# Token scales stored as rows of 512 B, and token rows transposed by DMA from SBUF to SBUF instead of on TensorE

**Profile.** One profiled execution on the slowest core, in us unless ns is written; L12 is line 12 of the kernel. 1 busy time (PEld: TensorE's weight loads), 2 busy tenths in 40 slices (PEclk: granted clock), 3 DMA queues, 4 the chain that ended last, 5 costly groups with the idle time before them and its releaser, 6 DMA issues.

```text
span 3228.1 us, 47328 instructions; the slowest of 8 cores (3185.1 to 3228.1 us)
## 1 busy us (share of the span) xinstructions
PE 2888.3 (89%) x15204; PEld 1438.9 (45%) x15204; DVE 2221.4 (69%) x2814; ACT 1607.1 (50%) x2005; POOL 811.6 (25%) x1231
## 2 busy tenths in 40 slices
PE   5678877887788779978999999999999999999997
PEld 2444444444444445433444444444444444444443
DVE  0434556634346554499888888988888898888880
ACT  2344333344433323255566556656665665656563
POOL 0000000000001000013344434434443443344331
PEclk9889999998899889999999999999999999999999
DMA  7699799998979998334564665556466656646556
GB/s 133 91 146 141 110 124 161 138 141 112 145 119 143 111 146 92 61 72 118 149 168 154 167 170 151 169 155 173 147 169 167 161 162 161 176 142 166 154 146 171
DMA packets 250244, 458.44 MB, mean 142 GB/s; under 512 B 91008, under 2 KB 95360, under 8 KB 241808
## 3 DMA queue, kind: packets, MB, share of 16 engines
q1 hardware_dynamic: 235520, 415.56, 61.6%
q0 software_dynamic: 14480, 39.85, 7.2%
HBM read 352.52 MB, written 92.31 MB: 138 GB/s over the span
## 4 chain that ended last, share of the span: by engine, by line
PE 62%; DMA 18%; DVE 9%; issue 6%; ACT 3%; POOL 0%; SPq 0%; DVEq 0%; another core or an unknown queue 0%; ACTq 0%; POOLq 0%
PE ps L695 23%; PE ps L660 21%; DMA stage<-w1t 9%; DMA stage<-w2t 8%; PE ps L630 5%; PE ps L615 4%; PE ps L538 4%; PE ps L558 3%; DVE HI L922 2%; DMA WkS<-wk 1%; DVE H L887 1%; DVE H L881 1%; DVE hs L864 1%; PE ps L547 1%; ACT ob L1068 1%
## 5 line engine op out<-in xcount | busy, mean ns | idle before, releaser
L660 PE MATMUL ps<-XQ,w1r 128*128 128x512 bf16 x4096 | 931.7, 381 | 23.4 <-DVE hs L864 21.3
L695 PE MATMUL ps<-w2r,HQ 128*128 128x512 fp8e4 x4096 | 931.0, 380 | 15.0 <-ACT ob L1068 13.7
L1029 ACT ACTIVATE H<-H,convb,tapw 128x512 f32<-128x512 f32 x512 | 388.6, 806 | 590.6 <-DVE H L887 590.5
L660 PEld LDWEIGHTS ps<-XQ,w1r 128*128 128x128 fp8e4 x4096 | 400.9, 98 | 506.0 <-issue 34.6
L695 PEld LDWEIGHTS ps<-w2r,HQ 128*128 128x128 bf16 x4096 | 398.9, 98 | 506.0 <-issue 37.4
L864 DVE TENSOR_TENSOR hs<-ps,sxb 128x1024 f32<-128x1024 f32 x256 | 312.1, 1219 | 193.6 <-PE ps L660 191.7
L476 POOL COPY hs<-carry 128x4 f32<-128x4 f32 x256 | 207.6, 811 | 607.9 <-DVE H L887 558.2
L881 DVE SCALAR_TENSOR_TENSOR H<-hs,tapa 128x512 f32<-128x512 f32 x512 | 359.8, 743 | 0.0
L887 DVE SCALAR_TENSOR_TENSOR H<-hs,tapb,H 128x512 f32<-128x512 f32 x512 | 359.8, 743 | 0.0
L455 POOL TENSOR_SCALAR small<-small 128x1 f32<-128x1 f32 x64 | 17.4, 271 | 1251.3 <-DVE small L813 1189.5
L538 PE MATMUL ps<-Wv,XT 128*128 128x512 bf16 x1024 | 256.9, 401 | 78.3 <-ACT PT L973 64.9
(11 more groups left out here) (100 smaller groups left out, 2347.9 us busy)
## 6 DMA issues: line engine op xcount, KB each, us to landing
w2r<-w2q_s SPq DMA_DIRECT2D x256, 512.0 KB, 3.6
w1r<-w1q_s SPq DMA_DIRECT2D x256, 256.0 KB, 3.2
xres<-x SPq DMA_DIRECT2D x64, 512.0 KB, 19.7
x_s<-x2b SPq DMA_DIRECT2D x64, 512.0 KB
stage<-w1t SPq DMA_DIRECT2D x32, 1024.0 KB, 19.8
stage<-w2t SPq DMA_DIRECT2D x32, 1024.0 KB, 20.0
ob<-x_s POOLq DMA_DIRECT2D x64, 512.0 KB, 7.2
y<-ob SPq DMA_DIRECT2D x64, 512.0 KB, 5.7
```

Of the source, the lines that this page charges most:

```text
L660: mm = e.matmul(bank(2 * half + c), w1r[n % 6][:, cd * 256 + c * 128:cd * 256 + (c + 1) * 128], XQ[u % 2][:, cd * 512:(cd + 1) * 512], sta ...
L695: mm = e.matmul(bank(4 + 2 * q + h), HQ[:, k * 512 + tok:k * 512 + tok + 128], w2r[m % 4][:, c * D + h * 512:c * D + (h + 1) * 512], start ...
L1029: e.activation(hslot(2 * P + c), hslot(2 * P + c), AF.Silu, bias=convb[:, ch:ch + 1], scale=tapw[:, ch:ch + 1]).then_inc(S["aSilu"], 1)
```

**Old kernel.**

- time, median of 3 runs: 3238.88 us (3234.51 to 3437.92)
- profiled execution: its time, its span on the slowest core: 3229.6 us, 3228.1 us
- busy share: PE, DVE, ACT, POOL: 89%, 69%, 50%, 25%
- attention / feed-forward, by the first L660 matmul: until about 1343 us / from there
- DMA busy share and rate, 160 to 240 us: 1.00, 146 GB/s
- DMA busy share and rate, 1280 to 1360 us: 0.42, 74 GB/s
- `stage` loads on the chain that ended last: w1t 9%, w2t 8% of the span
- `stage` loads, 64 of 1 MB, median from issue to landing: 19.8 us and 20.0 us
- stores of scales, 64 of 0.5 KB: issued in row behind each `xq_s` store

**Task.**

```python
Q = x @ Wq; K = x @ Wk; V = x @ Wv
w = softmax(where(causal, Q @ K.T / sqrt(1024), -inf))
x2 = layernorm(x + w @ V)
h = bit_linear(x2, w1)            # tokens x 4096
h = silu(depthwise_conv1d(h, conv_w, conv_b))
y = layernorm(x2 + bit_linear(h, w2))

def bit_linear(x, w):
    scale = 127.0 / clip(max(abs(x), axis=-1), 1e-05)      # one per token
    xq = clip(round(x * scale), -128, 127) / scale
    wscale = 1.0 / clip(mean(abs(w)), 1e-05)
    return xq @ (clip(round(w * wscale), -1, 1) / wscale).T
```

**Change tried.** The X units leave TensorE and ScalarE. Instead SyncE issues, for each tile, a DMA transpose from the cast rows in SBUF to `XT` in SBUF, five tiles ahead in the loop. The scales of four tiles (four columns of `sxa`) are transposed by one matmul on TensorE to four rows of 128 f32 (the C units), copied by ScalarE to `sxrow` and stored as four rows of 512 B: 16 such stores take the place of 64. Waits on the old units now stand on the DMA's semaphores.

```diff
@@ order of units
-    return ([("X", t, 0) for t in range(AHEAD)]
-            + [("V", t, h) for h in range(2) for t in range(AHEAD)]
+    return ([("V", t, h) for h in range(2) for t in range(AHEAD)]
...
-    x = [("X", t + AHEAD, 0)] if t + AHEAD < NT else []
     mixed = [u for pair in itertools.zip_longest(p, v) for u in pair if u]
-    return mixed + x
+    return mixed
...
+            + ([("C", t // 4 - 1, 0)] if t % 4 == 2 and t >= 6 else []))
...
+    sxrow = [at(f"sxrow{k}", 128, F32, oD + 45056 + 512 * (k + 1)) for k in range(2)]
...
     def tokens_of(t):
 
-        return evicted(("X", t, 0))
+        return slot("xtr", t)
@@ SyncE
+            def transpose_x(t):
+                w.wait_ge(S["vC"], t + 1)
+                if t > AHEAD:
+                    w.wait_ge(S["pS"], t - AHEAD - 1)
+                e.dma_start_transpose(
+                    XT[t // 4 % 6][:, :].rearrange("p (c q) -> p c q", q=512)[
+                        :, :, t % 4 * 128:(t % 4 + 1) * 128],
+                    cast_of(t)[:, :]).then_inc(slot("xtr", t)[0], 16)
...
-                e.dma_start(d_sx[t * 128:(t + 1) * 128].unsqueeze(1), sxa[:, t:t + 1]
-                            ).then_inc(slot("sxo", t)[0], 16)
...
+            def store_scales(u):
+                if u < NU - 1:
+                    w.wait_ge(*evicted(("C", u, 0)))
+                else:
+                    w.wait_ge(S["aC"], 1)
+                e.dma_start(d_sx[512 * u:512 * (u + 1)].rearrange("(q p) -> q p", p=128),
+                            sxrow[u % 2][0:4, :]).then_inc(slot("sxo", u)[0], 16)
...
             for t in range(7):
                 load_xres(t)
+            for t in range(AHEAD + 1):
+                transpose_x(t)
             for t in range(NT):
+                if t + AHEAD + 1 < NT:
+                    transpose_x(t + AHEAD + 1)
                 if t >= 2:
                     store_x2(t - 2)
+                if t % 4 == 3 and t >= 7:
+                    store_scales(t // 4 - 1)
...
                 if n == 1:
                     store_x2(NT - 1)
+                if n == 7:
+                    store_scales(NU - 1)
@@ TensorE
             def q_unit(g, k, b):
+                w.wait_ge(*tokens_of(2 * g))
                 w.wait_ge(*tokens_of(2 * g + 1))
...
-            def x_unit(t, b):
-                w.wait_ge(S["vC"], t + 1)
-                for cd in range(ND):
-                    mm = e.transpose(bank(b).bitcast(BF16)[:, cd * 128:(cd + 1) * 128],
-                                     cast_of(t)[:, cd * 128:(cd + 1) * 128], identB[:, :])
-                return mm
...
+            def c_unit(u, b):
+                w.wait_ge(S["vU"], 6 * (4 * u + 3) + 2)
+                return e.transpose(bank(b)[0:4, 0:128], sxa[:, 4 * u:4 * u + 4], identF[:, :])
...
+                if n == 6:
+                    w.wait_ge(S["vL"], 5 * (NT - 1) + 2)
+                    c_unit(NU - 1, 4).then_inc(S["pC"], 1)
@@ VectorE
             def cast_tokens(t):
                 w.wait_ge(*slot("xr", t))
                 if t >= 2:
-                    w.wait_ge(S["pRing"], RING_NO[("X", t - 2, 0)] + 1)
+                    w.wait_ge(*slot("xtr", t - 2))
@@ ScalarE
-                    elif u[0] == "X":
-                        dst = XT[u[1] // 4 % 6][:, :].rearrange(
-                            "p (c q) -> p c q", q=512)[:, :, u[1] % 4 * 128:(u[1] % 4 + 1) * 128]
-                        src = src.bitcast(BF16).rearrange("p (c q) -> p c q", q=128)
...
+            def scales_row(u, b):
+                if u >= 2:
+                    w.wait_ge(*slot("sxo", u - 2))
+                return e.copy(sxrow[u % 2][0:4, :], bank(b)[0:4, 0:128])
```

More of the change, by code:

```diff
@@ L99, in outer_units @@
     return (([] if t % NTS else values_of(t))
-            + ([("Q", b, 2 * (t % 2) + k) for k in range(2)] if 2 * b < NT else []) + means)
+            + ([("Q", b, 2 * (t % 2) + k) for k in range(2)] if 2 * b < NT else []) + means
+            + ([("C", t // 4 - 1, 0)] if t % 4 == 2 and t >= 6 else []))
 def build_program():
@@ L235, in build_program @@
     stage_sems = (
-        "pRing pS pA pF1 pX pTm pBc pF2 "
+        "pRing pS pA pC pF1 pX pTm pBc pF2 "
         "vW vC vS vL vU vTern vMean vE vT vM vF vQ "
-        "aInit aRing aS aN aAbs aX aSilu aMag aSq aQ aYe aYs aY "
+        "aInit aRing aC aS aN aAbs aX aSilu aMag aSq aQ aYe aYs aY "
         "gInit gN gFill gSave gClr gM gY").split()
     S = {n: es.enter_context(nc.semaphore(n)) for n in stage_sems}
-    NSLOT = {"c": 4, "wq": 1, "wk": 2, "wv": 2, "xr": 8, "x2o": 2, "xqo": 2,
+    NSLOT = {"c": 4, "wq": 1, "wk": 2, "wv": 2, "xr": 8, "xtr": 8, "x2o": 2, "xqo": 2,
              "sxo": 2, "pl": 2, "pst": 2, "xq": 2, "sxb": 2, "xqx": 1,
@@ L338, in load_scales @@
                     w.wait_ge(S["vE"], NP * (u - 1))
-                t = min(4 * u + 4, NT - 1)
-                for k in (t - 1, t):
+                for k in (u, min(u + 1, NU - 1)):
                     w.wait_ge(*slot("sxo", k))
@@ L594, in ring @@
                         mm = q_unit(u[1], u[2], b)
-                    elif u[0] == "X":
-                        mm = x_unit(u[1], b)
                     elif u[0] == "S":
                         mm = s_unit(u[1], b)
+                    elif u[0] == "C":
+                        mm = c_unit(u[1], b)
                     else:
@@ L685, in second_layer @@
                 if m == 0:
-                    w.wait_ge(S["vL"], 5 * NT)
+                    w.wait_ge(S["aC"], 1)
                     w.wait_ge(S["aX"], NP)
@@ L878, in taps @@
                     w.wait_ge(S["vQ"], (q - RING) // 4 + 1)
+                if P == 11:
+                    w.wait_ge(*slot("sxo", NU - 2))
+                    w.wait_ge(*slot("sxo", NU - 1))
                 for c in range(2):
@@ L955, in ring @@
                     src = bank(6 + r % 2)
+                    if u[0] == "C":
+                        scales_row(u[1], 6 + r % 2).then_inc(S["aRing"], 1)
+                        continue
                     if u[0] == "V":
@@ L1097, in _ @@
                     silu(n - 1)
+                if n == 6:
+                    w.wait_ge(S["pC"], 1)
+                    scales_row(NU - 1, 4).then_inc(S["aC"], 1)
                 for u, g in quant_of(n):
```

**Estimate beforehand.** The prediction took the DMA rings to pace many attention tiles: 143 us from 27 tiles plus 15 us from TensorE, less some 35 us for transposes, net about 124 us, so 3115 us, range 3035 to 3235.

**After the run.** Faster: a run takes 5.9% less time than it did.

The kernel after takes 3049.16 us (median) against 3237.84 us before: a ratio of 0.941, with a 95% interval of 0.9356 to 0.9464, so about 189 us less. The forecast was 3115 us in a range of 3035 to 3235 us.

The account below looks back on a forecast made before the run.

Parts of the forecast that it names:

- the DMA rings set the pace of the attention tiles: Attention stage: the DMA rings, not an engine, pace many tiles; weight-stage loads hold 17% of the chain, about 549 us.
- the tiny writes hold up each ring: DMA rings: token-scale stores of 128 pieces of 4 B block each ring, leaving 16 to 66 GB/s for 6 us.
- the paced tiles give back 27 x 5.3 = 143 us: Attention: 27 tiles held by stage loads each give back at least 5.3 us, 143 us in all.
- the count of 27: Attention: stage loads' 549 us of the chain, at a landing time of 19.8 us, is some 27 tiles.
- the price of a tile: Attention: each tile paced by the rings gives back at least 24.3 - 19.0 = 5.3 us.
- a paced tile of 24.3 us with a later one of 19.0 us: Attention: 24.3 us between two stage loads at few key tiles, against 19.0 us with more TensorE work and no load.
- the DMA transposes take back 35 us on the rings: DMA rings: the one added transpose per tile takes back some 35 us on the paced tiles, its latency hidden.
- its 2.25 us: DMA rings: a 128-row transpose costs about 2.25 us, taken from 9.0 us for the 512-row transpose from DRAM.
- The rival in the prediction: DMA rings: a transpose from SBUF costs 9.0 us per tile, kernel about 3315 us; slower by over 2% given 0.13.
- Its 2.5 us over the scale store: Slower case, in the rings: each 9.0 us transpose costs 2.5 us more than the scale store released, on 27 to 30 tiles.
- TensorE's relief is worth 15 us: Attention: TensorE loses its token transposes, which gains 15 us in the sum.
- the 0.45 us for about half of the tiles: Attention: TensorE loses 0.45 us per tile; where it paces the tile, about half of 64 x 0.45 = 29 us is gained.

**Why the direction was right, and which terms were mis-sized.**

**What caused the gain.** The main cause is the old scale store: 128 pieces of 4 B, one of each partition, written side by side into one run of 512 B of DRAM. Those stores held up the DMA rings, and everything queued behind them. With the scales stored as rows and tokens still transposed on TensorE, the kernel took 3036.87 us (0.9305 of before), as fast as the whole change at 3049.16 us; with the DMA transposes and the old scale stores it took 3390.62 and 3412.92 us. The transposes gained nothing in the measured time.

**That the DMA rings set the pace of the attention tiles: right.** DMA held 18% of the chain before and holds 2% after. The 1 MB loads of the two weight matrices landed after 19.8 and 20.0 us and now land after 7.4 and 6.1 us, and TensorE's work holds 79% of the chain instead of 62%.

**That the tiny writes hold up each ring: right in the place, wrong in the reason.** The prediction took the smallness of the pieces for the cause. Put into the kernel after, the same 128 pieces of 4 B for each tile cost nothing when they lay 512 B apart (3039.18 us) or 64 B apart (3040.34 us), and 360 us when they lay side by side (3400.0 us against 3040.34 us on the same chip). Neither the size alone nor the number alone costs: 128 pieces of 512 B cost nothing either (3037.92 us). It takes small pieces that lie side by side. How the memory handles several writers of one stretch was not seen; that they wait for each other fits the four runs with an extra store and is argued, not shown. The Trainium skill, "DMA: Bandwidth & Descriptors", section "Specifications", gives 512 B as the smallest transfer at line rate and says that below it the DMA engine does a read-modify-write. No run here shows a read-modify-write as such; 64 stores of 4 B pieces, 64 B or 512 B apart, show no cost of their size in the time of this kernel.

**That the paced tiles give back 27 x 5.3 = 143 us: too little.** With the scales stored as rows and nothing else changed, the profiled execution took 193 us less than that of the kernel before (3036.87 us against 3229.6 us); on one chip the means of the two kernels lie 225 us apart (3041.8 us against 3266.9 us). Counted from the start of each tile's residual add to the next on core 7 of both profiles, 27 of the 63 steps became shorter by more than 2 us, by 187 us together, 6.9 us each. So the count of 27 was met and the price of a tile was too low. The count was in part luck: on core 0 of the same two executions it is 23 steps and 150 us.

The price came from a comparison of a paced tile of 24.3 us with a later one of 19.0 us, and that one was no free-running tile. The matmuls of the product with V, on core 7 of the kernel before (timeline: start us, us, what) and its granted clock from 1199 to 1207 us (windows: busy us of PE, PEld, DVE, ACT and POOL, granted clock, DMA share, GB/s):

```profile
1150.74 4.55 PE L630 MATMUL ps<-V,PT 128*128 128x512 bf16 x12
1175.26 4.68 PE L630 MATMUL ps<-V,PT 128*128 128x512 bf16 x14
1200.63 6.07 PE L630 MATMUL ps<-V,PT 128*128 128x512 bf16 x16
...
1199.00:1207.00 8.00, 7.17 (x29) 3.46 (x30) 2.62 (x8) 2.07 (x5) 0.00 (x0) 0.59 0.78 62
```

and the same products on core 7 with the scales stored as rows:

```profile
974.90 2.75 PE L647 MATMUL ps<-V,PT 128*128 128x512 bf16 x12
992.28 3.19 PE L647 MATMUL ps<-V,PT 128*128 128x512 bf16 x14
1010.36 3.62 PE L647 MATMUL ps<-V,PT 128*128 128x512 bf16 x16
```

The paced tile itself went from 24.5 us (1150.74 to 1175.26) to 17.4 us (974.90 to 992.28): 7.1 us, not 5.3. The tile of 19.0 us began with sixteen matmuls that took 6.07 us instead of 3.62 us. Before them TensorE stood idle for 7.5 us in the wake of a late weight load and then ran eight short transposes, and the clock granted from 1199 to 1207 us was 0.59 of 2.4 GHz, near its lower level of 1.2 GHz; with the scales stored as rows it is 1.00 from 1010 to 1015 us. So the waits shown here cost more than their own length, and the tile taken as free had paid for one too. Over the whole span TensorE's busy time on core 7 fell from 2888.3 us to 2842.8 us for nearly the same matmuls.

**That the DMA transposes take back 35 us on the rings: not seen.** The prediction gives no working for the 35 us (27 tiles at its 2.25 us would be 61 us). At 3.7 us to landing with the rings free, and five tiles of lead, none ended a wait after the first tiles. The rings have the room: from 160 to 240 us they stand at a share of 0.77 where they stood at 1.00. The rival in the prediction, a kernel made slower because a transpose costs 9 us for each tile, shows up only where the old stores remain: there a transpose landed after 21.5 us, and the kernel was slower than before. (Its 2.5 us over the scale store should read 3.0 us, by the 6 us that the prediction itself gives to that store.)

**That TensorE's relief is worth 15 us: more on a core, nothing in the time.** On core 2, whose granted clock was nearly the same in both (0.988 and 0.987), the matmuls of M (Wq times the transpose of Wk), which stand ahead of the first scores, and the first matmul of the feed-forward stage give the length of the attention stage between them. The views by tile and by line, core 2, of the kernel after (name, ns minimum/median/maximum, first to last start in us):

```profile
L569 PE MATMUL ps<-WkS,WqS x128: 379/379/379, 68.8 to 96.2; 128*128 128x512 bf16 x128
...
L680 PE MATMUL ps<-XQ,w1r x4096: 376/379/631, 1132.4 to 2899.5; 128*128 128x512 bf16 x196
```

and of the kernel with the rows of scales alone:

```profile
L558 PE MATMUL ps<-WkS,WqS x128: 379/379/631, 51.9 to 81.0; 128*128 128x512 bf16 x128
...
L677 PE MATMUL ps<-XQ,w1r x4096: 376/379/634, 1149.3 to 2917.6; 128*128 128x512 bf16 x196
```

From the last matmul of M the kernel after needs 1132.4 - 96.2 = 1036.2 us, the other one 1149.3 - 81.0 = 1068.3 us: 32 us less, twice the forecast. The forecast counted the 0.45 us for about half of the tiles; with the rings free 46 of the 63 steps from one residual add to the next are at least 0.4 us shorter on this core. Half of the 32 us is spent at the start, where M ends 15.2 us later. There the prediction was silent: the first tiles cannot hide the latency of their transposes. From 20 to 50 us the rings were busy throughout, and the queue that loads the attention weights held 83.7% of their time. The chain of the slowest core after, 0 to 130 us:

```profile
13.23 9.68 SPq L298
23.01 24.42 DMA XT<-xb
...
48.28 10.71 DMA XT<-xb
...
69.41 27.64 PE ps L569 x128
```

A transpose takes 24.42 us to land there instead of the median 3.7 us, the V units (x times Wv) wait for it, and M, which starts at 52 us in the kernel with TensorE transposes, starts at 69 us. The other half, 17 us, is real on a core (3015.1 us against 3032.8 us) but not in the time, which is that of the slowest core. The profiled cores of the kernel after:

```profile
core 2: 3015.1 us, clock 0.988
...
core 7: 3056.6 us, clock 0.967
```

and of the kernel with the rows of scales alone:

```profile
core 2: 3032.8 us, clock 0.987
...
core 7: 3032.1 us, clock 0.987
```

In the kernel after some cores were granted less: core 7 stood at 0.80 and 0.81 of 2.4 GHz from 350 to 520 us, between the levels of 1.2 and 2.4 GHz, while its matmuls were busy in 91% and 95% of the time, and again at 0.81 from 960 to 1040 us. Its 32 matmuls of a Q unit (x times M) took 4.20 us there instead of 3.49 us. One execution with DMA transposes in which every core kept 0.984 or more took 3020.31 us (it had the extra store of 512 B pieces too). In the others with DMA transposes and free rings at least two cores stood at or below 0.980, against one in three of the kernel with TensorE transposes. Why these cores get less was not settled.

**In sum.** Forecast minus 124 us (its terms add up to 123), measured minus 189 us, in the direction and for the stage forecast. The scale stores were worth 193 us between the two profiled executions, 225 us on one chip, instead of 143 us; the transposes' load on the rings about nothing instead of 35 us; and TensorE's relief was given back at the start and to the clock of the slowest cores.

**What to carry to other kernels.**

When the rings are busy at a tenth of the rate that they reach elsewhere in the same trace, look at what was stored just before: a store of one 4 B element per partition, side by side in DRAM, cost 5.6 us of the kernel's time for each store when it was added here, and everything queued behind it paid. Turn such a column into a row on the chip first, or give each piece a stretch of its own (64 B apart was enough here). Then judge a change that adds DMA work by the rings as they are after that, not before: the same DMA transposes that made the kernel slower by over 110 us in blocked rings cost nothing in free ones.

**What the runs showed of the hardware that was not expected.**

- 128 pieces of 4 B in one run of 512 B of DRAM cost 360 us over 64 stores; the same pieces 64 B apart, 512 B apart, or 512 B long cost nothing that can be measured (3040.34, 3039.18 and 3037.92 us, against 3049.16 us for the kernel after without them).
- After TensorE had waited 7.5 us its granted clock was 0.59 for the next 8 us, and sixteen matmuls took 6.07 us instead of the 3.62 us at 1.00.
- A DMA transpose of 128 x 1024 bf16 from SBUF to SBUF lands in 3.7 us in free rings, in 21.5 us behind such stores (both medians), and in up to 24.4 us at the start of the kernel.
- With the same program and inputs of one shape the slowest of eight cores was granted 0.967 of the clock and the fastest 0.988; their spans differ by 41 us (3056.6 and 3015.1 us).
